# A two-layer graph network on one core: the last chunk of each block fetched row by row from the sync engine

## The chip, the cores and the metric

The kernel runs on one core of one Trainium2 chip. The metric is device time in microseconds (us); lower is better. In the text PE is TensorE, DVE is VectorE, ACT is ScalarE, POOL is GpSimd and SP is SyncE. A small q behind an engine's name (SPq) stands for its sequencer, which issues DMAs and runs register instructions.

## What is computed

A graph of 3125 nodes with 128 features each and 103125 edges, sorted by destination, passes through two layers. The first is a pair of graph convolutions and a weighted sum over edges; the second, which the change concerns, is a relational convolution with 16 edge types and a sum weighted by edge time:

```python
h = jnp.maximum(_layernorm(x), 0.0)
x = x + L0(h, edge_weight1, ..., src, dst)        # two graph convolutions, one weighted sum
h = jnp.maximum(_layernorm(x), 0.0)
# second layer, over the same edges:
msg = h[src]                                      # one row of 128 features per edge
agg = segment_sum(msg, dst * 16 + edge_type)      # per node and edge type, then divided by the counts
x_rgcn = einsum('nrd,rdo->no', agg, W) + h @ root + bias
agg_t = segment_sum(msg * w[:, None], dst)        # w: softmax-like weights by edge time
xc = x_rgcn + (agg_t / deg) @ tp_w + tp_b
x = x + layernorm(relu(xc)) * gamma + beta
```

## The kernel before

The nodes are cut into 25 tiles of 128. For the first 23 of them (`GT`) the last stage works in blocks, one block for each tile of destinations. The edges of a block fill 34 chunks (`BLC`) of 128 edge slots, sorted by destination, so that chunk n concerns only 16 neighbouring destinations (`RANGE[n]`). The last 2 tiles are treated densely, without gathers, spread over the blocks (the names with `dense_`).

Ahead of the stage, SP stores the normalised features to DRAM as `table3`: one row per node of 384 bf16 numbers (768 bytes), three bf16 parts whose sum is the float32 value. In a block,

- POOL gathers one chunk per instruction: line 638 is an indirect DMA that reads 128 rows of `table3`, at the 128 node numbers in column n of `idxs`, into slot n of `ring`, one row per partition. `ring` has as many slots as a block has chunks. Every fifth gather waits (`s_used`) until PE has used the chunks of the block before that stand in its slots, and a few wait for their node numbers (`s_idx`), which ACT copies window by window.
- DVE writes one-hot matrices of each group of five chunks (`onehots`), in three buffers.
- PE multiplies (`chunk`, lines 1889 to 1916): slot n as weights, three parts, against the one-hots, into sums of 26 destinations wide in PSUM. It waits for the landing of a group of five gathers (`landed[u]`) at the group's first chunk, and counts `s_used` up at each chunk's end.
- ACT evicts finished windows; PE multiplies block b-1's sums with the relations' weights after the fifth chunk of block b (`block_product`); DVE adds up, normalises and writes the result into `outt` (`store`, line 1241), and SP stores that to the output (lines 512 to 518). `store` waits (`s_out`) until the store before it has landed, as there is one buffer `outt`.

In the last block DVE also finishes three tiles: 21 between its one-hots of group 2 and 3, then 23 and 24, the dense ones, behind groups 3 and 4; tile 22 comes at the end. SP's program in this stage is the loop of output stores alone. The node numbers of all blocks stand in `srcC` in SBUF, one column per chunk.

Line 432 reads a flag into a register (`value_load`) once on each engine, to choose between this path and a general one that does not run here.

Of the kernel before, what the change touches and what calls it, by code (L numbers as in the profile page):

```python
# [7 lines left out]
I32 = mybir.dt.int32  # L8
# [6 lines left out]
ds = bass.ds  # L15

P = 128
# [20 lines left out]
def gnn_kernel(nc, x, src, dst, etype, eweight, eweight1, W1, b1, W2, b2, basis, comp, root, bias, tp_w, tp_b,  # L38
# [6 lines left out]
    NPAD = NT * P  # L45
# [36 lines left out]
    RC = R * RD  # L82
    PIECES = 5
    RK = 7
    BLC = PIECES * RK - 1
# [10 lines left out]
    RJ = 5  # L96
# [5 lines left out]
    QN = -(-P // QD)  # L102
# [9 lines left out]
    GT = NT - DT  # L112
# [3 lines left out]
    DALL = DG * DN  # L116
# [37 lines left out]
    table_dram = nc.dram_tensor("table_scratch", (NPAD, F), F32, kind="Internal").ap()  # L154
    y_dram = nc.dram_tensor("y_scratch", (NPAD, R * F), F32, kind="Internal").ap()
    inv_dram = nc.dram_tensor("inv_scratch", (R * NPAD,), F32, kind="Internal").ap()
    table3 = nc.dram_tensor("table3_scratch", (NPAD, 3 * F), BF16, kind="Internal").ap()

    def col(v):
# [3 lines left out]
    with ExitStack() as ctx:  # L163
# [3 lines left out]
        def sem(name):  # L167
            return ctx.enter_context(nc.semaphore("s_" + name))
# [18 lines left out]
        srcC = sb("srcC", [P, RSLOTS], I32)  # L187
# [102 lines left out]
        ring = carve([P, RING, 3 * F], BF16)  # L290
# [44 lines left out]
        def spare(words):  # L335
            d_at[0] += words
            assert d_at[0] <= 2 * BW * (P + WC)
            return oh_words[:, d_at[0] - words:d_at[0]]

        fin = spare(5 * F).rearrange("p (a f) -> p a f", f=F)  # L340
        outt = spare(F)
        St = spare((NT + 1) * DN).rearrange("p (s d) -> p s d", d=DN)
        d_words = w_part_flat.bitcast(F32)
        cntD = d_words[0:R, 0:DALL]
        d_iota = d_words[:, DALL:DALL + 2 * RC].bitcast(I16)
        d_lo = spare(DW * P // 2).bitcast(BF16).rearrange("p (g j c) -> p g j c", j=P, c=2)
        d_tim = spare(DW * 3 * WC // 2).bitcast(BF16).rearrange("p (g k j c) -> p g k j c", k=3, j=WC, c=2)
        d_key_words = spare(KD)
# [31 lines left out]
        g_wr, g_poolch = sem("g_wr"), sem("g_poolch")  # L380
# [35 lines left out]
        g_doh, g_dmm, g_sq = sem("g_doh"), sem("g_dmm"), sem("g_sq")  # L416
        g_trn, g_rel, g_blk, g_chain, g_var, g_rt, g_res, g_store = (
            sem(n) for n in ("g_trn", "g_rel", "g_blk", "g_chain", "g_var", "g_rt", "g_res", "g_store"))

        s_deq, s_dco, s_doh, s_dbu, s_dev, s_dsp, s_dtm, s_dap, s_dac = (  # L420
            g_invd, g_sq, g_doh, g_dmm, g_tcopy, g_chain, g_inv, g_ymm, g_trn)
# [31 lines left out]
        def _(sp):  # L453
# [41 lines left out]
            with sp.If(fast == 1):  # L495

                for g in range(4):
                    sp.wait_ge(s_evac, (g + 1) * GB)
                    sp.dma_start(spill_dram[g], ATB[:, g, :]).then_inc(spilled[g], 16)
                sp.wait_ge(s_built, 4 + NBATCH)  # L500
                sp.dma_start(basis_s, basis.rearrange("b i o -> i b o")).then_inc(s_basis, 16)
                for g in range(4):
                    sp.wait_ge(s_applied, 2 + NG + g + 1)
                    sp.dma_start(ATB[:, g, :], spill_dram[g]).then_inc(reloaded[g], 16)
                sp.wait_ge(s_pdv, 2 * NT)
                sp.dma_start(table_dram.rearrange("(t p) f -> p t f", p=P), H).then_inc(v_tab, 16)
                for i in range(5):
                    sp.wait_ge(s_h3, 10 + i + 1)
                    sp.dma_start(table3.rearrange("(t p) f -> p t f", p=P)[:, i * TP:(i + 1) * TP, :],
                                 H3[:, i * TP:(i + 1) * TP, :]).then_inc(s_table, 16)  # L510
                sp.sem_inc(s_out, 16)
                with sp.Fori(0, GT - 1) as b:
                    sp.wait_ge(s_res, b + 1)
                    sp.dma_start(out[ds(b * P, P), :], outt).then_inc(s_out, 16)
                for n, tile in enumerate((*range(GT, NT), GT - 1)):
                    sp.wait_ge(s_res, GT + n)
                    rows = min(P, N - tile * P)
                    sp.dma_start(out[tile * P:tile * P + rows, :], outt[0:rows, :]).then_inc(s_out, 16)
                sp.wait_ge(s_out, 16 + 16 * NT)
# [32 lines left out]
        def _(pool):  # L552
# [46 lines left out]
            with pool.If(fast == 1):  # L599

                pool.wait_ge(s_h3, 10)
                relation_weights(Chain(pool, s_poolch))
                pool.sem_inc(s_wr, 1)
                pool.wait_ge(v_tab, 16)

                def gather(i, half, count):


                    pool.wait_ge(v_used, i * (2 * VRING) + (half * VRING + RJ))
                    g.tensor_copy(v_ix[:, half * VRING:half * VRING + count],  # L610
                                  srcC[:, ds(i * (2 * VRING) + (V0 + half * VRING), count)]).then_inc(v_ixs, 1)
                    pool.wait_ge(v_ixs, i * 2 + (half + 1))
                    for n in range(count):
                        if n % RJ == 0:
                            pool.wait_ge(v_used, i * (2 * VRING) + (half * VRING + n + RJ))
                            pool.sem_inc(s_gate, 1)
                        g.indirect_dma_start(v_ring[:, n, :], None, table_dram, bass.IndirectOffsetOnAxis(  # L617
                            ap=v_ix[:, half * VRING + n:half * VRING + n + 1], axis=0)).then_inc(v_landed[n // RJ], 16)

                with pool.Fori(0, VN // (2 * VRING)) as i:  # L620
                    for half in range(2):
                        gather(i, half, VRING)
                whole = VN // (2 * VRING)
                for half in range(2):
                    if VN > whole * 2 * VRING + half * VRING:
                        gather(whole, half, min(VRING, VN - whole * 2 * VRING - half * VRING))

                pool.wait_ge(s_table, 16 * 5)

                def gather_block(b):  # L630
                    for n in range(BLC):
                        if n == 0 or n in IXEND:
                            pool.wait_ge(s_idx, b * QN + (sum(n >= e for e in IXEND) + 1))
                            pool.sem_inc(s_gate, 1)
                        if n % RJ == 0:
                            pool.wait_ge(s_used, b * BLC + min(n + RJ, BLC))
                            pool.sem_inc(s_gate, 1)
                        g.indirect_dma_start(ring[:, n, :], None, table3,  # L638
                                             bass.IndirectOffsetOnAxis(ap=idxs[:, n:n + 1], axis=0)
                                             ).then_inc(landed[n // RJ], 16)  # L640

                with pool.Fori(0, GT) as b:
                    gather_block(b)
# [978 lines left out]
        def _(pe):  # L1622
# [257 lines left out]
            with pe.If(fast == 1):  # L1880
# [8 lines left out]
                def chunk(b, n, first):  # L1889
                    u, j = n // RJ, n % RJ  # L1890
                    if j == 0:
                        pe.wait_ge(s_ohr, b * len(BUF) + (u + 1))
                    if n == 0:
                        if not first:
                            pe.wait_ge(s_timd, b * 2)
                        t_.matmul(bank[2], zerob, clear[:, 0:512], start=True, stop=False, skip_group_check=True)
                    for q in range(QN):
                        if QFIRST[q] == n:
                            pe.wait_ge(s_wind, b * QN + (q + 1 if q > 1 else 2 - q))
                            t_.matmul(bank[q % 2], zerob, clear[:, 0:512], start=True, stop=False, skip_group_check=True)  # L1900
                    if j == 0:
                        size = 16 * min(RJ, BLC - n)
                        pe.wait_ge(landed[u], b * size + size)
                    d0 = RANGE[n]
                    moving = oh_all[:, BUF[u], j, :].rearrange("p (k d) -> p k d", d=RD)
                    rel, typ = (oh[:, BUF[u], j * RD:(j + 1) * RD] for oh in (oh_rel, oh_typ))
                    for k in range(3):
                        row = ring[:, n, k * F:(k + 1) * F]
                        for q in range(QN):
                            a0, a1 = max(d0, q * QD), min(d0 + RD, (q + 1) * QD)  # L1910
                            if a0 < a1:
                                t_.matmul(bank[q % 2][:, 0:RK3 * QD].rearrange("p (k d) -> p k d", d=QD)[  # L1912
                                    :, :, a0 - q * QD:a1 - q * QD], row, moving[:, :, a0 - d0:a1 - d0],
                                    start=False, stop=False, skip_group_check=True)
                    t_.matmul(bank[2][0:R, DK + d0:DK + d0 + RD], typ, rel, start=False, stop=False,  # L1915
                              skip_group_check=True).then_inc(s_used, 1)
# [139 lines left out]
```

## Time and profile before

| | |
|---|---|
| time, median of 2 runs | 1832.13 us (1831.17 to 1833.1) |
| the profiled execution | 1835.47 us, of which the span is 1833.7 us |
| granted TensorE clock, mean of the span | 0.908 of full speed |
| PE matmul, weight load | 1533.9 us busy (84%), 1036.6 us (57%) |
| DVE, ACT | 1247.0 us (68%), 472.0 us (26%) |
| POOL | 1026.9 us (56%) |
| gathers of line 638 | 782, 762.9 us busy |

The profile is of one execution. Busy time counts data instructions of an engine; register, branch, semaphore and DMA-issuing instructions on the sequencers are not in it, which is why SP has no busy time. Idle time ahead of an instruction is put down to what ended it; "issue" means that nothing shown was waited for. The times of lines in the profile are from the span's start.

### The profile page before, as it was taken

What the parts mean: (1) busy time and instruction counts of PE and PEld (TensorE: products, weight loads), DVE (VectorE), ACT (ScalarE), POOL (GpSimd) and SP (SyncE); (2) the same over time, 40 slices, a digit from 0 to 9 for tenths busy, and PEclk for the clock granted to TensorE, in tenths of its full rate; (3) what the DMA queues carried; (4) which work ended last, traced back from release to release, by engine and by line L of the source; (5) the groups of instructions that cost most, each with busy time, mean ns of one, the idle gap of its engine ahead of it and who ended that gap; (6) DMA issues with size and microseconds to landing.
All of it is one profiled execution on the core that took longest, in us unless ns stands there. A gap on an engine that the chain in (4) does not pass through costs nothing.

```text
span 1833.7 us, 41466 instructions
## 1 busy us (share of the span) xinstructions
PE 1533.9 (84%) x15354; PEld 1036.6 (57%) x15454; DVE 1247.0 (68%) x3389; ACT 472.0 (26%) x1156; POOL 1026.9 (56%) x928
## 2 busy tenths in 40 slices
PE   3745999998799999757989898989898989888885
PEld 3733666556667677624555555555565656555553
DVE  7989997705899998545656566565656565656555
ACT  7154555101222222221212212130202031212000
POOL 1500000593855442057777777777777777777771
PEclk9976999998699999868989998999897989898987
DMA  4301300231000000032222222222222222222320
GB/s 122 103 1 57 134 37 16 102 123 38 23 26 26 25 24 16 1 104 80 80 77 81 78 79 78 80 77 78 80 77 78 80 79 77 79 79 79 81 80 20
DMA packets 59733, 121.81 MB, mean 66 GB/s; under 512 B 17411, under 2 KB 42214, under 8 KB 58311
## 3 DMA queue, kind: packets, MB, share of 16 engines
q0 software_dynamic: 41536, 87.42, 17.2%
q1 hardware_dynamic: 18052, 32.56, 5.2%
q8 instruction: 79, 1.29, 0.3%
q14 instruction: 66, 0.54, 0.1%
HBM read 102.68 MB, written 17.24 MB: 65 GB/s over the span
## 4 chain that ended last, share of the span: by engine, by line
PE 43%; DVE 18%; POOL 15%; issue 14%; DMA 6%; ACT 2%; DVEq 2%; POOLq 0%; ACTq 0%; SPq 0%
PE bank L1912 14%; POOL arena L638 13%; PE bank L1731 7%; PE bank L1968 6%; DMA arena<-table_scratch,arena 5%; PE bank L1929 4%; DVE oh_words L923 4%; PE bank L1915 3%; DVE oh_words L938 2%; PE bank L1708 2%; PE bank L1735 2%; POOL H L610 1%; DVE ew1C L933 1%; DVE arena L768 1%; PE bank L1748 1%
## 5 line engine op out<-in xcount | busy, mean ns | idle before, releaser
L638 POOL DMA_INDIRECT arena<-table_scratch,arena x782 | 762.9, 976 | 326.1 <-issue 303.3
L1912 PE MATMUL bank<-arena 128*128 128x304 bf16 (+15 forms) x3381 | 507.3, 280 | 99.7 <-DMA arena<-table_scratch,arena 74.7
L1912 PEld LDWEIGHTS bank<-arena 128*128 128x128 bf16 x3381 | 263.2, 102 | 179.0 <-issue 41.3
L1538 ACT COPY wide<-bank 128x494 f32<-128x494 f32 (+1 forms) x115 | 65.4, 568 | 703.8 <-PE bank L1915 690.8
L1179 DVE TENSOR_TENSOR arena<-arena 128x80 bf16<-128x80 bf16 (+1 forms) x322 | 62.5, 236 | 265.3 <-PE bank L1915 265.3
L1731 PE MATMUL bank<-arena,H 128*128 128x400 bf16 x1200 | 234.0, 336 | 0.0
L1915 PEld LDWEIGHTS bank<-arena 128*16 128x16 bf16 x782 | 67.0, 86 | 188.1 <-issue 151.3
L1183 DVE TENSOR_SCALAR arena<-iota_h,arena 128x256 bf16<-128x256 int16 x782 | 172.6, 301 | 0.0
L1708 PE MATMUL bank<-oh_words 128*128 128x50 bf16 x4200 | 144.8, 192 | 28.0 <-DVE oh_words L938 26.1
L617 POOL DMA_INDIRECT H<-table_scratch,H x90 | 123.1, 1368 | 77.7 <-PE bank L1819 50.3
L1968 PE MATMUL bank<-arena,H 128*128 128x380 bf16 x750 | 164.3, 327 | 0.0
L1708 PEld LDWEIGHTS bank<-oh_words 128*128 128x128 bf16 x4200 | 134.5, 102 | 47.6 <-DVE oh_words L938 42.9
L1201 DVE SCALAR_TENSOR_TENSOR oh_words<-bank,arena,oh_words 128x128 f32<-128x128 f32 x400 | 140.2, 350 | 17.0 <-PE bank L1929 1.9
L590 POOL TENSOR_TENSOR Wr<-oh_words,compb 128x2048 f32<-128x2048 f32 x1 | 4.2, 4207 | 254.9 <-DVE H L449 254.9
L1731 PEld LDWEIGHTS bank<-arena,H 128*128 128x128 bf16 x1200 | 108.4, 98 | 64.6 <-issue 3.3
L1915 PE MATMUL bank<-arena 128*16 128x16 bf16 x782 | 138.9, 178 | 0.0
L1439 ACT COPY arena<-bank 128x500 f32<-128x500 f32 x140 | 80.7, 576 | 224.6 <-PE bank L1708 221.3
L938 DVE TENSOR_TENSOR oh_words<-ew1C,w_part 128x1500 bf16<-128x1500 bf16 x140 | 130.4, 931 | 0.0
L1735 PE MATMUL bank<-arena,wide 128*128 128x400 f32 x300 | 130.3, 536 | 0.0
L923 DVE TENSOR_TENSOR oh_words<-iota,loB 128x2560 bf16<-128x2560 bf16 x80 | 118.9, 1486 | 10.0 <-PE bank L1704 8.2
L1559 ACT CAST arena<-bank 128x416 bf16<-128x416 f32 x200 | 89.0, 497 | 101.3 <-PE bank L1959 100.2
L935 DVE TENSOR_TENSOR oh_words<-iota,loB 128x1280 bf16<-128x1280 bf16 x140 | 114.4, 817 | 0.0
(289 smaller groups left out, 2042.9 us busy)
## 6 DMA issues: line engine op xcount, KB each, us to landing
arena<-table_scratch,arena POOLq DMA_INDIRECT x782
spill_scratch<-arena SPq DMA_DIRECT2D x4, 2500.0 KB, 8.0
arena<-spill_scratch SPq DMA_DIRECT2D x4, 2500.0 KB, 9.6
table_scratch<-H SPq DMA_DIRECT2D x5, 480.0 KB, 2.9
table_scratch<-wide SPq DMA_DIRECT2D x1, 1600.0 KB, 7.4
out_dram<-oh_words SPq DMA_DIRECT2D x24, 64.0 KB
H<-table_scratch,H POOLq DMA_INDIRECT x90
edge_scratch<-arena SPq DMA_DIRECT2D x1, 1160.2 KB
```

What stands on the lines that cost most here:

```text
L617: g.indirect_dma_start(v_ring[:, n, :], None, table_dram, bass.IndirectOffsetOnAxis(ap=v_ix[:, half * VRING + n:half * VRING + n + 1], axi ...
L638: g.indirect_dma_start(ring[:, n, :], None, table3, bass.IndirectOffsetOnAxis(ap=idxs[:, n:n + 1], axis=0)).then_inc(landed[n // RJ], 16)
L923: v.tensor_tensor(oh_lo_b[:, half], iotas(P, HB // 2, 0, P), pairs(loB[:, ds(c0, HB)], P), ALU.is_equal)
L938: v.tensor_tensor(w_dh[:, k % 2], w_eq[:, k % 2].unsqueeze(2).to_broadcast(shape), w_part[:, ds(g0, BW // 2)].unsqueeze(3).to_broadcast(sh ...
L1183: v.tensor_scalar(oh_all[:, to, j, 0:RC], iota_h[:, 0:RC], now[:, n + j, 0:1], None, ALU.is_equal)
L1201: v.scalar_tensor_tensor(fin[:, r % 2, :], bank[4 + r // 4][:, (r % 4) * F:(r % 4 + 1) * F], inv[:, 1, r:r + 1], fin[:, (r + 1) % 2, :], A ...
L1708: mm = t_.matmul(to, w_lo[:, i % 2, w // 2, :, w % 2], w_dh[:, i % 2, w // 2, part, :, w % 2], start=(part == 0), stop=(part == 2))
L1731: mm = t_.matmul(to, H3[:, hi, k * F:(k + 1) * F], block, start=(hi == 0 and k == 0), stop=(hi == NT - 1 and k == 2))
L1735: mm = t_.matmul(to, H[:, hi, :], block, start=(hi == 0), stop=(hi == NT - 1))
L1912: t_.matmul(bank[q % 2][:, 0:RK3 * QD].rearrange("p (k d) -> p k d", d=QD)[:, :, a0 - q * QD:a1 - q * QD], row, moving[:, :, a0 - d0:a1 - d0],
L1915: t_.matmul(bank[2][0:R, DK + d0:DK + d0 + RD], typ, rel, start=False, stop=False, skip_group_check=True).then_inc(s_used, 1)
L1968: mm = t_.matmul(bank[2][:, 0:DK], H3[:, t, k * F:(k + 1) * F], S[:, t, :], start=False, stop=False, skip_group_check=True)
```

## The change

Of the 34 chunks of a block, POOL gathers only the first 33. The last, `ring[:, 33, :]`, is fetched by SP. After the table is stored, SP writes the node numbers of all blocks' last chunks from `srcC` to a new DRAM tensor, one row of 128 numbers per block. For each block it loads that row into partition 0 of SBUF (`row_list`), waits until PE has used the last chunk of the block before, and then for each of 128 partitions reads the node number into a register and issues a DMA of one row of `table3` into that partition of the ring's slot. Each 32 rows count up one of four semaphores, and PE waits for all four ahead of chunk 33. The output stores stay on SP, each behind the rows of the next block.

```diff
+    rows_dram = nc.dram_tensor("rows_scratch", (GT, P), I32, kind="Internal").ap()
...
+        row_list = d_words[0:1, DALL + 2 * RC:DALL + 2 * RC + P].bitcast(I32)
...
+        s_rowi, s_gate4 = g_wr, g_yout
+        s_rows = (g_poolch, g_taken, g_ycopy, g_rows)
...
+                sp.wait_ge(s_idx, QN)
+                sp.dma_start(rows_dram.rearrange("b p -> p b"), srcC[:, 0:GT * BLC].rearrange("p (b n) -> p b n", n=BLC)[:, :, BLC - 1],
+                             allow_slow_non_contiguous=True).then_inc(s_rowi, 16)
+                sp.wait_ge(s_rowi, 16)
+                sp.wait_ge(s_table, 16 * 5)
                 sp.sem_inc(s_out, 16)
-                with sp.Fori(0, GT - 1) as b:
-                    sp.wait_ge(s_res, b + 1)
-                    sp.dma_start(out[ds(b * P, P), :], outt).then_inc(s_out, 16)
+
+                def gather_rows(b):
+
+                    sp.dma_start(row_list, rows_dram[ds(b, 1), :]).then_inc(s_rowi, 16)
+                    sp.wait_ge(s_rowi, b * 16 + 32)
+                    sp.sem_inc(s_gate4, 1)
+                    sp.wait_ge(s_used, b * BLC + BLC)
+                    sp.sem_inc(s_gate4, 1)
+                    for p in range(P):
+                        node = sp.value_load(row_list[0:1, p:p + 1], min_val=0, max_val=NPAD - 1)
+                        sp.dma_start(ring[p:p + 1, BLC - 1, :], table3[ds(node, 1), :]).then_inc(s_rows[p // 32], 16)
+
+                gather_rows(0)
+                with sp.Fori(1, GT) as b:
+                    gather_rows(b)
+                    sp.wait_ge(s_res, b)
+                    sp.dma_start(out[ds(b * P - P, P), :], outt).then_inc(s_out, 16)
                 for n, tile in enumerate((*range(GT, NT), GT - 1)):
                     sp.wait_ge(s_res, GT + n)
...
                 def gather_block(b):
-                    for n in range(BLC):
+                    for n in range(BLC - 1):
...
-                        size = 16 * min(RJ, BLC - n)
+                        size = 16 * min(RJ, BLC - 1 - n)
                         pe.wait_ge(landed[u], b * size + size)
+                    if n == BLC - 1:
+                        for part in range(4):
+                            pe.wait_ge(s_rows[part], b * (4 * P) + 4 * P)
```

The counter `s_used` starts at 34 and rises by one per chunk.

SP's program before, from the stores of the table to the last stage's output stores. ISA stands for an instruction on registers or a wait.

```order
L509 DMA table_scratch<-H 128x5x384 [waits s_h3] x5
L512 UNCONDITIONAL_BRANCH
L512 ISA
L514 ISA [waits s_res]
L514 DMA out_dram<-oh_words 128x128
L512 REGISTER_ALU
L512 COMPARE_AND_BRANCH
L518 DMA out_dram<-oh_words 128x128 [waits s_res]
```

SP's program now, where the rows of block 0 end and the loop over the other blocks begins (`w_part` is the memory of `row_list`, `arena` that of the ring, `table_scratch` here the row table).

```order
L531 DMA arena<-table_scratch 1x384
L534 UNCONDITIONAL_BRANCH
L534 ISA
L524 DMA w_part<-rows_scratch 1x128
L525 ISA
L527 ISA [waits s_g_wr]
L530 TENSOR_LOAD w_part [waits s_used]
L530 ISA x2
L531 ISA
L531 DMA arena<-table_scratch 1x384
```

The last four lines are one row of the chunk: a load, three register instructions and a DMA. They follow 127 more times, without the wait, which only the first load has.

The end of that loop on SP, behind the last row:

```order
L530 TENSOR_LOAD w_part
L530 ISA x2
L531 ISA
L531 DMA arena<-table_scratch 1x384
L537 ISA [waits s_res]
L537 DMA out_dram<-oh_words 128x128
L534 REGISTER_ALU
L534 COMPARE_AND_BRANCH
L541 DMA out_dram<-oh_words 128x128 [waits s_res]
```

The output store, which was the loop's only DMA, stands behind the block's 128 row DMAs.

PE at the end of block 0, before: the last two chunks, without a wait between them.

```order
L1912 MATMUL bank<-arena 128x19x16 x3
L1915 MATMUL bank<-arena 16x16
L1912 MATMUL bank<-arena 128x19x16 x3
L1915 MATMUL bank<-arena 16x16
L1983 UNCONDITIONAL_BRANCH
```

PE at the same place now: the first matmul of the last chunk waits for the four semaphores of the rows.

```order
L1938 MATMUL bank<-arena 128x19x16 x3
L1941 MATMUL bank<-arena 16x16
L1938 MATMUL bank<-arena 128x19x16 [waits s_g_ycopy,s_g_rows,s_g_taken,s_g_poolch]
L1938 MATMUL bank<-arena 128x19x16 x2
L1941 MATMUL bank<-arena 16x16
L2009 UNCONDITIONAL_BRANCH
```

Nothing else moved on PE; the same wait stands at the end of every block.

## Rows read from the trace of the kernel before

**Rows 1.** The page: busy tenths of POOL in 40 equal slices of the span.

```profile
POOL 1500000593855442057777777777777777777771
```

**Rows 2.** The table by stretches, of the stage from 795 us on.

```profile
core 0: us, PE busy (x) PEld busy (x) DVE busy (x) ACT busy (x) POOL busy (x), PEclk, DMA share, GB/s
795.00:1834.00 1039.00, 895.33 (x6601) 565.38 (x6701) 605.85 (x2340) 191.10 (x616) 761.92 (x781) 0.90 0.28 76
```

**Rows 3.** The view of line 638, the gathers: ns shortest/median/longest, then waits.

```profile
L638 POOL DMA_INDIRECT arena<-table_scratch,arena x782: 945/949/2034, 793.8 to 1793.9; - x196
...
  issue: 303.3, 707
  PE bank L1915: 22.3, 73
...
  PE bank L1912: 74.7, 53
```

**Rows 4.** The timeline of POOL: start, us, instruction, [idle before].

```profile
1099.86 0.96 POOL L638 DMA_INDIRECT arena<-table_scratch,arena  x1 [0.30 <-issue]
```

**Rows 5.** The view of line 1896, PE's first instruction in each block.

```profile
L1896 PEld LDWEIGHTS bank<-clear,zerob x23: 95/96/105, 799.5 to 1758.6; 128*128 128x128 bf16 x23
```

**Rows 6.** The waits of SP's queue: us in total, times, longest.

```profile
SPq L514 <- DVE oh_words L1241: 970.6, 22, 75.9
```

**Rows 7.** The view of line 432, the register load on SP and DVE.

```profile
L432 SPq TENSOR_LOAD <-flag x1: 474/474/474, 117.9 to 117.9; - x1
...
L432 DVEq TENSOR_LOAD <-flag x1: 551/551/551, 117.9 to 117.9; - x1
...
L432 SPq FUSED_REGOPS  x1: 194/194/194, 118.4 to 118.4; - x1
...
L432 SPq SEQ_ASSERT  x1: 29/29/29, 118.6 to 118.6; - x1
...
L432 DVEq FUSED_REGOPS  x1: 219/219/219, 118.9 to 118.9; - x1
```

**Rows 8.** The view of line 514, the output store.

```profile
L514 SPq FUSED_REGOPS  x22: 46/46/57, 866.3 to 1778.5; - x22
L514 SPq MOVE out_dram<-oh_words x22: 29/29/38, 866.4 to 1778.6; - x22
L514 SPq DMA_DIRECT2D out_dram<-oh_words x22: 337/337/373, 866.5 to 1778.7; - x22
```

**Rows 9.** Small issues: the view of line 484, and the timeline.

```profile
L484 SPq DMA_DIRECT2D st<-start_scratch x5: 299/300/647, 53.7 to 55.4; - x5
...
53.69 2.02 SPq L484 DMA_DIRECT2D st<-start_scratch  x5
```

**Rows 10.** Issues with KB and us to landing, and the view of line 509.

```profile
start_scratch<-st SPq DMA_DIRECT2D x1, 13.0 KB, 1.5
startw<-start_scratch SPq DMA_DIRECT2D x1, 6.5 KB, 2.6
...
table_scratch<-wide SPq DMA_DIRECT2D x1, 1600.0 KB, 7.4
...
L509 SPq DMA_DIRECT2D table_scratch<-H x5: 360/360/370, 779.0 to 789.8; - x5
```

**Rows 11.** The timeline of PE: one chunk without other work between.

```profile
1106.48 0.55 PE L1912 MATMUL bank<-arena 128*128 128x304 bf16 x3
1106.96 0.18 PE L1915 MATMUL bank<-arena 128*16 128x16 bf16 x1
```

**Rows 12.** The timeline of the last block: DVE's write of tile 23's result.

```profile
1790.02 0.35 DVE L1241 TENSOR_TENSOR oh_words<-oh_words,xN 128x128 f32<-128x128 f32 x1
```

**Rows 13.** The view of line 492, longer issues.

```profile
L492 SPq DMA_DIRECT2D gammab<-in_L_gnn_gamma_dram x1: 434/434/434, 60.2 to 60.2; - x1
L492 SPq DMA_DIRECT2D betab<-in_L_gnn_beta_dram x1: 672/672/672, 60.6 to 60.6; - x1
```

**Rows 14.** The waits of the stage, PE's at a block's start.

```profile
PEld bank L1896 <- ACT arena L1548: 25.9, 20, 1.5
```

## Prediction

> **What bounds the kernel now.** I first read the busy slices of the page for the stage to look at. The change touches nothing ahead of about 790 us; from there to the end POOL stands at an even 7 tenths [rows 1]. The table by stretches says the same of POOL and sets PE beside it: over 795 to 1834 us PE is busy 895 us and POOL 762 us of 1039 us [rows 2]. By busy time PE would be the bound. The line of the gathers says otherwise: 782 gathers start between 793.8 and 1793.9 us, one every 1.28 us, nearly all with 0.30 us of the engine's own issue time ahead, and only 22.3 us of POOL's idle time was a wait for PE; PE did wait for what the gathers fetch [rows 3]. In the timeline the reader sees this rhythm: some 0.95 us busy, 0.30 us of issue, and again [rows 4]. So POOL is one unbroken stream, and 34 gathers of 1.28 us make 43.5 us. PE starts its blocks at 799.5 to 1758.6 us, 22 periods of 43.6 us [rows 5]: the stream sets the block's period. SP, the engine that gets the new work, sits idle through the stage: its 22 stores waited 970.6 us for DVE [rows 6].
>
> **What is removed.** One gather in 34, 1.28 us a block, 23 x 1.28 = 29 us at most if nothing else took its place.
>
> **What is added, by row.** For each of 128 rows SP runs, in this order and one after the other, a register load from SBUF, two register instructions of the check of its limits, an address computation, a move and a DMA issue. The trace has each of them once.
> - The load: the same `value_load` stands once on every engine, at line 432; on SP it took 474 ns, then 194 ns of fused register operations and 29 ns of the assertion. The other engines agree, the slowest, DVE, with 551 and 219 ns [rows 7]. The register operations need the loaded value, so nothing in a row overlaps.
> - The address and the DMA: the output store already takes a row address from a register, 46 ns fused operation, 29 ns move, 337 ns issue [rows 8]. That store has 128 rows. Issues of 25 short pieces took 300 ns [rows 9]; a single row is nearest to these, so 300 ns.
> - The gaps: the five issues of line 484 took 2.02 us together [rows 9], of which 4 x 0.300 + 0.647 = 1.847 us are the issues; four gaps of 0.043 us. Six instructions, 0.26 us.
>
> Sum: 0.474 + 0.194 + 0.029 + 0.046 + 0.029 + 0.300 + 0.26 = 1.33 us a row, 128 rows = 170.2 us. That is four times the block's period of 43.6 us. The whole of the change hangs on this number.
>
> The Trainium skill (DMA: Bandwidth & Descriptors, Latency and other measured facts) puts a floor of some 600 ns under a register load, and says that several are unrolled to spread it. Here the load was 474 ns, below that floor; by the page's figure a row would be an estimated 1.46 us and the time by the sum below about 5220 us. Nor does this code spread it: each load is followed by its own use.
>
> **Where it lies.** SP may not begin the rows of block b before PE has used the last chunk of block b-1 (they share the ring slot), and PE's chunk 33 of block b waits for all 128 rows. So rows and chunk 33 form one chain, and the rest of a block (33 chunks, 33 gathers, one-hots, products, the dense work), 43.6 us before, runs beside the rows and is hidden even if PE at a lower granted clock took twice as long. A block's period becomes the rows plus a handover. On SP: the store of the result before (0.5 us with its gaps [rows 8]), the loop's end and head (0.3, four register instructions like the store's), the issue of the load of the next row list (0.5) and its landing. Landings of small transfers on this queue: 1.5 us (13 KB) and 2.6 us (6.5 KB in short pieces) [rows 10]. I take 2.6. Sum 3.9 us. On PE's side in the same time: landing of the last row (2.6 again) and one chunk, 0.55 and 0.18 us overlapping [rows 11]: shorter, so hidden. Period 170.2 + 3.9 = 174.1 us.
>
> **The start.** SP's last store of the table is issued at 789.8 us [rows 10]. Then comes the new store of the row lists, 23 x 128 single words. The nearest row has 13 x 128 words and 2.6 us; in proportion 4.6 us. With the issue 795.2; the first list (0.5 + 2.6) makes 798.3 us. Its bounds, 2.6 us and the 7.4 us of the 1600 KB store [rows 10], move the total by 3 us at most.
>
> **The end.** The result of tile 21 is stored by SP only behind the rows of block 22, and DVE may not write the next result (tile 23, in the same buffer) before that store has landed. Before, DVE wrote it at 1790.02 and the span ended 43.7 us later, with one-hots, 14 chunks and the results of two tiles still to come [rows 12]; the gathers had ended at 1793.9 [rows 3]. So these 43.7 us move behind SP's rows whole: 0.5 + 2.6 + 43.7 = 46.8 us. PE comes out of a long wait here; some us more are possible.
>
> **Sum.** 798.3 + 22 x 174.1 + 170.2 + 46.8 = 4845.5 us of span, against 1833.7. The profiled execution took 1835.47 us, 1.8 us more than its span, and lay 3.3 us above the median of the two runs; 4847 less these 3 is about 4845 us, which I predict. In one line the time is 798.3 + 22 x 3.9 + 46.8 + 1.8 = 932.7 us and 23 x 128 = 2944 rows: each 0.1 us on a row is 294 us of the total.
>
> **Bounds of a row.** Not below: were the load not waited for at all (0.05 us, like a register instruction) and its check as short as the 46 ns of the store's, 0.76 us a row, 3170 us. Not above: the slowest load and check of the engines (551 + 219 ns [rows 7]) and an issue of 672 ns, the longest of the bias loads [rows 13], 1.81 us, 6260 us. I take the middle value because it uses SP's own durations. Two things no row shows: whether a load is slower while the stage's transfers run, and whether the unrolled loop of some 770 instructions waits for its code at the jump back. The first moves the row; the second is 22 times a wait that on PE's own loop never exceeds the 1.5 us or so at a block's start, 33 us at most [rows 14].
>
> **Rivals.**
> 1. SP keeps up: loads and issues run into each other so that a row costs under 43.6/128 = 0.34 us. Then POOL's shorter stream is the bound and the time is 1835 - 29 = 1806 us, -1.6%, within what counts as no change. For it: SP is idle for 970 us. Against: the issue alone is 0.30 us, and the load's value is needed by the next instruction. The Trainium skill (DMA: Bandwidth & Descriptors, Issuing engines are not separate DMA queues) stands on this side: the time in which an engine starts a DMA is usually small beside the DMA. No row here agrees: 128 issues of 0.30 us are 38 us, nearly a block. Chance 0.02.
> 2. Cheap rows: the 194 ns behind the load and part of the 474 ns belong to a first load and shrink in a stream; under 1.11 us a row, so 3170 to 4200 us. For it: one sample, and 46 ns elsewhere for the same kind of instruction. Against: the engines show it alike. Chance 0.09.
> 3. Dear rows: the load meets the stage's traffic, or issues close behind each other cost 0.43 us, as the loads of the biases do [rows 13], and the load what DVE's cost: 0.551 + 0.219 + 0.029 + 0.046 + 0.029 + 0.43 + 0.26 = 1.56 us, 5525 us and up. That floor of the Trainium skill points this way (DMA: Bandwidth & Descriptors, as above). Chance 0.09.
>
> **How the numbers follow.** The forecast holds rows from 1.11 to 1.55 us, 932.7 + 2944 x row = 4200 to 5500 us, chance 0.80; rivals 2 and 3 lie either side. Range 4200 to 5500. By all of these but the first rival, the kernel is slower by over 2% (about what a measurement of it can tell from no change): 0.98; within 2% 0.015; faster by more 0.005, should the shorter stream also remove some of PE's waits.
>
> **What would show it.** In the profile after: 128 loads per block on SP, median near 474 ns, then near 194 and 300; PE's starts of a block some 174 us apart; PE's longest wait at the last chunk, for DMA from the sync queue; POOL busy under 2 tenths; SP's row issues with almost no idle time but 4 us per block. A period of 42 us would prove the sum wrong altogether; a period of 120 or 230 us, the load or the issue. If DVE's store in the last block does not wait for SP, my end is 40 us too late.

## The result and the profile after

| | before | after |
|---|---|---|
| time, median of 2 runs | 1832.13 us (1831.17 to 1833.1) | 4672.47 us (4671.37 to 4673.56) |
| ratio of the times, 95% interval | 1 | 2.551 (2.543 to 2.560) |
| span of the profiled execution | 1833.7 us | 4671.7 us |
| start of one block of PE to the next, mean of 22 | 43.6 us | 166.6 us |
| POOL busy from 795 us to the end | 762 of 1039 us | 743 of 3877 us |

The kernel is two and a half times slower, 173 us (3.6%) below the predicted 4845 us and inside the range.

The page of the kernel after: its slices (they answer to [rows 1]; here a slice is 117 us), and the chain that ended last with its shares by engine and by line.

```profile
PE   4799897132033033113203303311330330231022
POOL 2007651321122022022112202202210220220100
...
SPq 63%; issue 22%; DVE 7%; PE 5%; DMA 1%; DVEq 1%; POOL 1%; ACT 1%; POOLq 0%
SPq L530 41%; SPq L531 21%; PE bank L1754 3%; DVE oh_words L946 2%; DVE oh_words L961 1%; PE bank L1731 1%; PE bank L1758 1%; DMA w_part<-rows_scratch 1%; POOL H L633 1%; DVE ew1C L956 1%; DVE arena L791 1%; PE bank L1771 0%; DVE oh_words L947 0%; DMA rows_scratch<-srcC 0%; DVE oh_words L1224 0%
```

From slice 8 on PE is busy about a quarter and POOL a fifth of the time, and the chain runs over SP's queue: the register loads of line 530 and the row DMAs of line 531. How long each instruction of a row takes, the views of the two lines say (ns shortest, median, longest; then first and last start). The trace has six per row, as the prediction counted; the listing of SP's program has five, without the move.

```profile
L530 SPq TENSOR_LOAD <-w_part x2944: 436/482/657, 810.0 to 4625.1; - x197
L530 SPq FUSED_REGOPS  x2944: 147/152/166, 810.5 to 4625.6; - x197
L530 SPq SEQ_ASSERT  x2944: 18/18/23, 810.7 to 4625.8; - x197
...
L531 SPq FUSED_REGOPS  x2944: 37/37/48, 810.7 to 4625.9; - x197
L531 SPq MOVE arena<-table_scratch x2944: 29/29/39, 810.8 to 4626.0; - x197
L531 SPq DMA_DIRECT2D arena<-table_scratch x2944: 264/265/310, 810.9 to 4626.1; - x197
```

The medians add up to 0.983 us. In the last block SP is past its wait for the slot at 4466.1 us, by the view of line 528, and the last issue ends at 4626.4: 160.3 us for 128 rows, 1.252 us each, so 0.27 us are gaps. The mean of all 23 blocks is 160.55 us. The loop's list loads start at 970.9 to 4464.5 us, 21 periods of 166.4 us.

The waits of the stage show the rest of the machine standing behind this, and SP behind very little (us in total, times, longest):

```profile
PE bank L1938 <- DMA arena<-table_scratch: 2709.0, 22, 131.8
POOL arena L661 <- ACT arena L1565: 2605.2, 38, 116.8
...
SPq L526 <- DMA w_part<-rows_scratch: 23.6, 23, 2.6
SPq L520 <- DMA rows_scratch<-srcC: 16.9, 1, 16.9
...
SPq L528 <- PE bank L1941: 0.7, 1, 0.7
```

PE waits in 22 blocks for the rows, 123 us each. POOL waits for node numbers that ACT copies only when the last chunk is used. SP's wait for the ring slot (line 528) cost 0.7 us once. Two of SP's waits are new and small: the list of each block, and the store of all lists at the start.

The table by stretches, from 795 us on, against [rows 2]:

```profile
795.00:4672.00 3877.00, 927.31 (x6701) 569.52 (x6701) 603.55 (x2340) 191.48 (x616) 742.73 (x758) 0.61 0.08 21
```

The view of line 1919, PE's first instruction of a block, against [rows 5]:

```profile
L1919 PEld LDWEIGHTS bank<-clear,zerob x23: 102/105/106, 799.5 to 4463.7; 128*128 128x128 bf16 x23
```

The mean granted clock fell from 0.90 to 0.61 in the stage, with PE idle three quarters of the time. PE's own work grew from 895 to 927 us: that costs nothing beside 2709 us of waiting.

Between two blocks SP does what follows. First its DMA issues in the timeline (start, us):

```profile
1125.83 7.70 SPq L531 DMA_DIRECT2D arena<-table_scratch  x7
1133.74 0.42 SPq L537 DMA_DIRECT2D out_dram<-oh_words  x1
1137.75 0.27 SPq L524 DMA_DIRECT2D w_part<-rows_scratch  x1
1140.57 8.96 SPq L531 DMA_DIRECT2D arena<-table_scratch  x8
```

Then the register instructions of the loop's own line, 534, in the same stretch:

```profile
L534 SPq COMPARE_BRANCH  x1: 55/55/55, 1134.6 to 1134.6; - x1
L534 SPq FUSED_REGOPS  x1: 50/50/50, 1137.6 to 1137.6; - x1
```

From the branch at 1134.6 to the first instruction of the loop at 1137.6 nothing runs on SP and no semaphore is waited for. What the DMA queues moved from 1134.7 to 1137.6 us (packets, MB, share of 16 engines) has code in it:

```profile
q14 instruction: 2, 0.02, 2.1%
```

The pause is half of the handover, and the prediction's sum had left it out. It stands at each of the loop's 21 jumps back, 2.9 us in the mean.

### The profile page after: what moved, and what is told of

Same layout as the page of the kernel before. It is cut to its first block, busy times and chain, and to the rows that moved or that the text cites. A ratio compares the mean times of both kernels' runs of the same rounds, so it can differ in the third digit from the quotient of the medians.

```text
span 4671.7 us, 59411 instructions
## 1 busy us (share of the span) xinstructions
PE 1563.9 (33%) x15454; PEld 1039.2 (22%) x15454; DVE 1244.7 (27%) x3389; ACT 472.0 (10%) x1156; POOL 1007.4 (22%) x905
## 4 chain that ended last, share of the span: by engine, by line
SPq 63%; issue 22%; DVE 7%; PE 5%; DMA 1%; DVEq 1%; POOL 1%; ACT 1%; POOLq 0%
SPq L530 41%; SPq L531 21%; PE bank L1754 3%; DVE oh_words L946 2%; DVE oh_words L961 1%; PE bank L1731 1%; PE bank L1758 1%; DMA w_part<-rows_scratch 1%; POOL H L633 1%; DVE ew1C L956 1%; DVE arena L791 1%; PE bank L1771 0%; DVE oh_words L947 0%; DMA rows_scratch<-srcC 0%; DVE oh_words L1224 0%
## 5 line engine op out<-in xcount | busy, mean ns | idle before, releaser
L1938 PE MATMUL bank<-arena 128*128 128x304 bf16 (+15 forms) x3381 | 517.3, 284 | 2865.2 <-DMA arena<-table_scratch 2709.0
L661 POOL DMA_INDIRECT arena<-table_scratch,arena x759 | 743.7, 980 | 3020.3 <-ACT arena L1565 2605.2
L1224 DVE SCALAR_TENSOR_TENSOR oh_words<-bank,arena,oh_words 128x128 f32<-128x128 f32 x400 | 140.1, 350 | 16.9 <-PE bank L1955 1.9
L1955 PE MATMUL bank<-Wr,wide 128*128 128x128 f32 (+1 forms) x800 | 98.2, 282 | 0.0
```

Of the source, the lines that this page charges most:

```text
L661: g.indirect_dma_start(ring[:, n, :], None, table3, bass.IndirectOffsetOnAxis(ap=idxs[:, n:n + 1], axis=0)).then_inc(landed[n // RJ], 16)
```

## The experiments

The theory: SP's instructions, one after the other, set the period of a block, 128 rows of 1.25 us and a handover. The rivals: that the transfers of single rows are slow in themselves; that a cost per block (the wait for the slot, the landing) does it; and, on the size of the terms, where in a row and in the handover the time lies. Times below are of one execution each, for the last experiment the median of five; the kernel before took 1834.48 us beside the first four and 1834.86 us (median of 9) beside the others.

**Without the loads.** The 128 DMAs stay, with fixed addresses: the check, the address operation and the move go with the load, and the rows fetched are not the chunk's.

```diff
-                        node = sp.value_load(row_list[0:1, p:p + 1], min_val=0, max_val=NPAD - 1)
-                        sp.dma_start(ring[p:p + 1, BLC - 1, :], table3[ds(node, 1), :]).then_inc(s_rows[p // 32], 16)
+                        sp.dma_start(ring[p:p + 1, BLC - 1, :], table3[24 * p:24 * p + 1, :]).then_inc(s_rows[p // 32], 16)
```

> The loads are gone: the 128 row DMAs of a block fetch fixed rows of the table (0, 24, 48, ...) instead of the chunk's, so the last chunk's messages are not the graph's; everything else stays. Theory (SP's chain of instructions sets the period): a row is then one issue of 0.265 us and a gap of 0.04, 39 us a block; with the 5.7 us of handover measured in the changed kernel the period is 45 us and the time 810 + 23 x 39 + 22 x 5.7 + 47 = about 1880 us. Rival (the single-row transfers themselves are slow, through one queue with one row each): the rows land no faster, the period stays far above 60 us and the time above 2300 us.

Measured: 1818.91 us, below the kernel before. Its row DMAs, PE's starts of a block, and POOL's gathers with what waited for them:

```profile
L530 SPq DMA_DIRECT2D arena<-table_scratch x2944: 211/252/335, 815.1 to 1772.8; - x197
...
L1918 PEld LDWEIGHTS bank<-clear,zerob x23: 95/96/105, 802.9 to 1734.9; 128*128 128x128 bf16 x23
...
L660 POOL DMA_INDIRECT arena<-table_scratch,arena x759: 942/949/2220, 797.2 to 1769.0; - x190
```

The same number of rows through the same queue holds nothing up: the rival of slow transfers is out. The period is (1734.9 - 802.9) / 22 = 42.4 us, which is POOL's 33 gathers of 1.28 us, so SP is hidden here and POOL is the bound again. The expected 1880 us was too high: I had kept SP's handover of 5.7 us, but with this short loop it shrinks to 2.7 us where SP does not wait for the slot, as the timeline shows between the store (line 536) and the next list (line 524):

```profile
900.35 37.31 SPq L530 DMA_DIRECT2D arena<-table_scratch  x128
937.87 0.38 SPq L536 DMA_DIRECT2D out_dram<-oh_words  x1
938.90 0.24 SPq L524 DMA_DIRECT2D w_part<-rows_scratch  x1
```

0.65 us lie between them instead of the 3.6 us above, and of these 0.2 us are at the jump. This already says that the pause at the jump is not a cost of every jump.

The kernel before is beaten by 15.6 us, and not by the 29 us of 23 gathers. Most of the rest is lost at the two ends: PE's first block starts 3.4 us later (802.9 against 799.5 us [rows 5]), and in the last block DVE waits for the store of tile 21, which stands behind the rows here too:

```profile
1774.90 0.29 DVE L1263 TENSOR_TENSOR oh_words<-oh_words,xN 128x128 f32<-128x128 f32 x1 [8.48 <-DMA out_dram<-oh_words]
```

**Loads without the check of the limits.**

```diff
-                        node = sp.value_load(row_list[0:1, p:p + 1], min_val=0, max_val=NPAD - 1)
+                        node = nc.values_load(row_list[0:1, p:p + 1], engines=[mybir.EngineType.SP], min_val=0, max_val=NPAD - 1,
+                                              skip_runtime_bounds_check_because="node numbers are below 3125")
```

> Each load loses the check of its limits: one fused register operation (152 ns) and one assertion (18 ns) less per row, with their gaps 0.27 us. Theory (each instruction of the row adds up): 0.98 us a row, 810 + 2944 x 0.98 + 22 x 5.7 + 47 = about 3870 us. Rival (the 152 ns are mostly the wait for the loaded value, so the next register operation takes them over): 1.15 us a row, about 4370 us, and the address operation grows from 37 to some 150 ns.

Measured: 3844.49 us, 828 us less than the changed kernel, 0.281 us for each of 2944 rows. The address operation behind the load keeps its length:

```profile
L531 SPq FUSED_REGOPS  x2944: 37/37/48, 812.3 to 3799.1; - x197
```

So the 152 ns of the check are its own and no hidden wait for the loaded value, and each instruction of a row adds its time and its gap.

**Eight numbers per load**, with the checks kept.

```diff
-                    for p in range(P):
-                        node = sp.value_load(row_list[0:1, p:p + 1], min_val=0, max_val=NPAD - 1)
-                        sp.dma_start(ring[p:p + 1, BLC - 1, :], ...)
+                    for p0 in range(0, P, 8):
+                        _, nodes = nc.values_load_multi_w_load_instructions(row_list[0:1, p0:p0 + 8], engines=[mybir.EngineType.SP], ...)
+                        for i, node in enumerate(nodes):
+                            p = p0 + i
+                            sp.dma_start(ring[p:p + 1, BLC - 1, :], ...)
```

> One load fetches eight node numbers into eight registers; the checks stay, one per number. Theory (a load's 0.48 us is a fixed round trip): 0.77 + 0.48/8 = 0.83 us a row, 810 + 2944 x 0.83 + 22 x 5.7 + 47 = about 3430 us. Rival, after the Trainium skill (Runtime: NRT & Kernel Launch), which gives some 200 ns per register even for several at once: eight registers 1.6 us, 0.97 us a row, about 3840 us.

Measured: 3277.24 us, below both. The views of the load and of the issue:

```profile
L530 SPq TENSOR_LOAD <-w_part x368: 696/777/970, 816.3 to 3225.5; - x184
...
L533 SPq DMA_DIRECT2D arena<-table_scratch x2944: 224/225/316, 819.7 to 3231.7; - x197
```

Eight numbers take 0.78 us and one 0.48 us: a round trip and some 42 ns for each further number ((777 - 482) / 7). The Trainium skill (Runtime: NRT & Kernel Launch, Instruction fetch mechanics) has some 200 ns per register, even for several at once; it says so of loads from HBM, and these loads, from SBUF, show 42 ns. The issue fell from 265 to 225 ns in the seven rows of eight that have no load or check between them and the issue before; neither side had expected that, and it takes some 103 us off. The load itself cost 109 us more than the theory's 0.06 us a row. The rest of the 153 us below the theory's figure is mostly in the gaps around a load, which eight rows now share (some 130 us), and in a handover shorter by about 0.7 us a block.

**Eight numbers per load and no checks**, the two edits together.

> Eight node numbers per load and no checks. Theory: address, move and issue with their gaps 0.45 us and a share of the load of 0.06 us, 0.51 us a row, 810 + 2944 x 0.51 + 22 x 5.7 + 47 = about 2490 us. If a load costs some 0.2 us per register: 0.65 us a row, about 2900 us. Rival (single-row transfers cannot run closer than one each 1.25 us): no gain on the unchecked single loads.

Measured: 2514.19 us. The two edits apart saved 0.281 and 0.474 us per row (the time's difference over 2944 rows), together 0.733: they add up to within 0.02 us, as they do on one chain. At 0.52 us a row SP is still that chain, above the 0.34 us that POOL's period could hide at most. Rows at this rate also rule out a limit of 1.25 us for each single-row transfer.

**Half of the rows.** SP fetches rows 64 to 127; POOL's 34th gather takes rows 0 to 63.

```diff
-                    for p in range(P):
+                    for p in range(P // 2, P):
...
-                        g.indirect_dma_start(ring[:, n, :], None, table3,
-                                             bass.IndirectOffsetOnAxis(ap=idxs[:, n:n + 1], axis=0)
+                        h = P // 2 if n == BLC - 1 else P
+                        g.indirect_dma_start(ring[0:h, n, :], None, table3,
+                                             bass.IndirectOffsetOnAxis(ap=idxs[0:h, n:n + 1], axis=0)
```

> SP fetches only rows 64 to 127 of the last chunk; POOL gathers rows 0 to 63 with one gather of 64 rows. Theory (period = rows x 1.25 us + handover): 64 x 1.253 + 6.0 = 86 us a block, 810 + 23 x 80.2 + 22 x 6.0 + 47 = about 2835 us. Rival (a cost per block, such as the wait for the slot or the landings, and not the rows): much less than half of the loss goes, above 3300 us. The run also shows what a gather of half the rows costs POOL, against 0.95 us for 128.

Measured: 2837.51 us. 1472 rows less save 1835 us, 1.25 us each: the cost is per row. The timeline of POOL holds the surprise, at the end of block 0 a gather of 128 rows and then the one of 64:

```profile
838.90 0.94 POOL L662 DMA_INDIRECT arena<-table_scratch,arena  x1 [0.30 <-issue]
840.15 0.91 POOL L662 DMA_INDIRECT arena<-table_scratch,arena  x1 [0.30 <-issue]
```

Half the rows cost POOL 0.03 us less. Between these two sizes a gather is paid by the instruction, so taking half a chunk off POOL relieves it of almost nothing.

**The loop written out.** SP's loop over the blocks becomes 22 copies with fixed addresses for list and store.

```diff
-                with sp.Fori(1, GT) as b:
+                for b in range(1, GT):
                     gather_rows(b)
                     sp.wait_ge(s_res, b)
-                    sp.dma_start(out[ds(b * P - P, P), :], outt).then_inc(s_out, 16)
+                    sp.dma_start(out[b * P - P:b * P, :], outt).then_inc(s_out, 16)
```

> SP's loop over the blocks is written out 22 times, with fixed addresses for the list and the store; nothing else changes. Theory (of the 6 us between the last row of a block and the first of the next, 2.9 us are the jump back to code that has to be fetched again): these go, 22 x 2.9 = 64 us, about 4608 us, and the store and the list load follow each other without a gap. Rival (the gap is the store's or the list's, not the jump's): no change, 4660 to 4680 us.

Measured: 4600.92 us, 71.6 us less. Store, list and rows stand close together now:

```profile
1137.93 0.38 SPq L537 DMA_DIRECT2D out_dram<-oh_words  x1
1138.36 0.28 SPq L524 DMA_DIRECT2D w_part<-rows_scratch  x1
1141.47 17.58 SPq L531 DMA_DIRECT2D arena<-table_scratch  x15
```

0.05 us in place of 3.6 us between the store and the list. The pause was the jump's, in a long loop: with half of the rows, some 400 instructions in the loop, it was still there (3.0 us), and without the loads, some 140, it was 0.2 us. The Trainium skill (Runtime: NRT & Kernel Launch, Instruction fetch mechanics) says that a taken branch to code outside the fetched window has to fetch it before going on; both runs agree, the pause being there, with instructions moving in it, when the loop has 128 rows of six instructions, and gone without a jump as well as with one instruction per row.

**The last stores between the rows.** In the last block SP stores tiles 21, 23 and 24 behind rows 63, 79 and 95.

```diff
-                with sp.Fori(1, GT) as b:
+                with sp.Fori(1, GT - 1) as b:
...
+                gather_rows(GT - 1, {63: (GT - 1, GT - 2), 79: (GT, GT), 95: (GT + 1, GT + 1)})
+                stored(GT + 2, GT - 1)
```

> In the last block SP issues the stores of tiles 21, 23 and 24 between its rows (behind rows 63, 79 and 95) instead of behind all of them. Theory (DVE waits 133 us in the last block for the store of tile 21, and the 45 us from there to the end come wholly after the rows): DVE and PE finish the dense tiles beside the rows, only the last row's landing, chunk 33 and tile 22's result stay behind them, as in the kernel before from PE's last chunk at 1817 us to 1833.7: some 19 us instead of 45, about 4646 us. Rival (the tail is the same chain whatever the order of the stores): 4665 to 4680 us.

Measured: 4654.6 us, 17.9 us less. DVE's result of tile 23 in the changed kernel, and then here with PE's last chunk:

```profile
4628.29 0.29 DVE L1264 TENSOR_TENSOR oh_words<-oh_words,xN 128x128 f32<-128x128 f32 x1 [133.15 <-DMA out_dram<-oh_words]
```

```profile
4552.66 0.29 DVE L1269 TENSOR_TENSOR oh_words<-oh_words,xN 128x128 f32<-128x128 f32 x1 [50.55 <-DMA out_dram<-oh_words]
...
4633.72 0.92 PE L1943 MATMUL bank<-arena 128*128 128x304 bf16 x3 [51.19 <-DMA arena<-table_scratch]
```

The wait for the store of tile 21 fell from 133 to 51 us, the dense tiles were finished beside the rows, and only 20 us follow the last row's issue (4632.7 to the span's end, 4652.7) instead of 45.3. The rows themselves ended 6 us later than in the changed kernel: they started 4 us later, and three stores stood between them. That is most of the difference from the expected gain.

**Every second block, hidden.** SP fetches the last chunk of the 11 odd blocks alone, into a slot of its own beside the ring, eight numbers per load, unchecked. The slot lets it start one block ahead; the stores stand between its rows. In the diff `row_numbers` loads the list of block 2p - 1 and waits until block 2p - 3 has used the slot; `some_rows` fetches rows with eight numbers per load.

```diff
+        odd_slot = d_words[:, DALL + 2 * RC + P:DALL + 2 * RC + P + 3 * F // 2].bitcast(BF16)
...
+                with sp.Fori(2, GT // 2 + 1) as p:
+                    row_numbers(p)
+                    some_rows(0, 56)
+                    stored(p * 2 - 3)
+                    some_rows(56, P)
+                    stored(p * 2 - 2)
...
+                gather_block(0, BLC)
+                with pool.Fori(1, GT // 2 + 1) as p:
+                    gather_block(p * 2 - 1, BLC - 1)
+                    gather_block(p * 2, BLC)
```

> SP fetches the last chunk only in the 11 odd blocks (1, 3, ..., 21), into a slot of its own, with eight node numbers per load and no checks, so that it has two block periods for it and may start while the block before still runs; the output stores stand between the rows. Theory (SP hides when its rows fit: 128 x 0.52 + some 6 = 73 us in 2 x 43 us): POOL's stream is the bound again and loses 11 gathers of 1.28 us: 14 us less than the kernel before, about 1819 us, ratio 0.992. Rival (PE or DVE bind as soon as POOL has a little room): the gain stays under 5 us, 1828 us or more. Second rival (SP's row transfers disturb the gathers): the gathers grow and the time is above the kernel before.

Measured: 1820.63 us, median of 5 (1817.37 to 1821.83), against 1834.86 us: ratio 0.992, interval 0.9906 to 0.9934. The view of the gathers' line, and the waits of SP's queue, here for the slot:

```profile
L677 POOL DMA_INDIRECT arena<-table_scratch,arena x771: 945/949/2232, 794.5 to 1779.3; - x193
```

```profile
SPq L529 <- PE bank L1964: 114.0, 10, 14.2
```

POOL's last gather starts at 1779.3 instead of 1793.9 us [rows 3], 14.6 us earlier, and the whole gains 14.2 us: the gather is still 949 ns, so the rows do not disturb it, and SP now waits 11 us in each of ten pairs of blocks. The same idea pays as soon as SP's work fits beside POOL's, though little: 0.8%, clear of the noise but under the 2% from which a kernel is called faster here.

## Why the prediction came out as it did

**What bounds the kernel before.** POOL's stream of gathers, 1.28 us each: borne out twice, by 23 gathers less without loads (period 42.4 us) and by 11 less in every second block (14.2 us).

**The row.** The working had 1.33 us, 128 x 1.33 = 170.2 us; measured 1.25 us, 160.55 us in the mean of the blocks. The load was right: 482 ns, the single sample had 474. The Trainium skill's floor of some 600 ns (DMA: Bandwidth & Descriptors, Latency and other measured facts) does not hold here, with a median of 482 ns and 436 ns the shortest of 2944. Four terms were too large: the check behind the load (0.194 taken from the single sample, 0.152 measured), the assertion (0.029; 0.018), the address (0.046; 0.037) and the issue (0.300 taken from transfers of 25 pieces; 0.265). The gaps were right, 0.27 for 0.26. Over 23 blocks this is 222 us too much, and the step that missed most: one execution early in the program was taken for the steady cost of the check, and a transfer of 25 pieces for that of a single row. Why that early check is longer, no run shows.

**The handover.** 3.9 us predicted; 5.8 us measured from block 1 on and 2.3 us behind block 0, where no jump and no store come in between: 124 us in all instead of 86. The step that failed is the sentence that no more than 1.5 us of waiting for code could come at a jump, 33 us at most, which was then not put in the sum: its row is a wait of PE for ACT, which bounds no jump of SP, and the jump took 2.9 us each time, 61 us. The list's landing was over-estimated in turn: 2.6 us in the sum, where SP waited 1.0 us on average.

**The start.** 798.3 us predicted, 810.0 measured. The store of the row lists, 2944 single words, was scaled from a load of 1664 words to 4.6 us, with 7.4 us as its bound; SP waited 16.9 us for it. The bound was wrong too: it came from a load of single words and from a store of long rows, and neither stood for a store of single words.

**The end.** 46.8 us predicted, 45.3 measured, and the mechanism (tile 21's store behind the rows, DVE waiting for it) is shown by the run with the stores between the rows.

The sum closes: 810.0 + 23 x 160.55 + 2.3 + 21 x 5.78 + 45.3 = 4671.7 us of span, as measured, and the four differences, -222, +38, +12 and -1.5, are the 174 us between the predicted span and the measured one. The mechanism, one chain of rows and handovers on SP, was right. That the total came within 3.6% while the row was 6% too long is in part luck: the jump and the list store, both left too small, gave back 50 us.

**The rivals.** Cheap rows went the right way in part (the check shrinks in a stream) but far from 1.11 us; dear rows did not occur, the stage's traffic left the load at 482 ns. The rival in which SP keeps up was right that a short enough row hides: with 0.30 us a row the kernel ran at 1818.91 us, though not at the rival's 1806, so the issue time that was held against it is small enough; the registers are not. Its threshold of 0.34 us leaves out the handover: with the shortest one of that run, 2.7 us, the period of 42.4 us leaves an estimated 0.31 us a row.

## What to carry to other kernels

Before work moves to an idle queue, multiply its instructions by their own durations, register loads and checks included, and compare with the period of what it is to hide behind: here 1.25 us a row against an estimated 0.31 allowed. A register load cost 0.48 us for one number and 0.78 us for eight, so load several numbers at once and check them elsewhere; keep a queue's loop short, or write it out; and give the queue a buffer of its own and as many periods as its work needs. Where a gather of half the rows costs as much as a whole one, only whole gathers are worth taking away.

## What the runs showed that was not expected

- A gather of 64 rows took 0.91 us, one of 128 rows 0.94 us.
- A jump back in a long loop on SP stopped it for 2.9 us each time; with the loop written out it was gone, and with one instruction per row it was 0.2 us.
- A DMA issue took 265 ns when a register load stood between it and the issue before, and 225 ns when only the address operation and the move did; why, no run shows.
- A load of eight numbers took 0.78 us against 0.48 us for one.
- A store of 2944 single words to DRAM took 17 to 19 us to land, in each run that had it.
